# Attention scores of four heads in float32 row tiles of 32, with the maxima turned by TensorE, beside a feed-forward of 4-bit weights

**Profiler page.** How to read it: one execution, slowest core, us unless ns; L and a number is a source line. 1 busy time by engine, 2 the same in 40 slices (tenths; PEclk the granted TensorE clock), 3 DMA queues, 4 the chain that set the end, 5 groups by cost and what they waited for, 6 DMA issues and landing times. The chain is left out here.

```text
span 197.6 us, 2473 instructions; the slowest of 8 cores (190.1 to 197.6 us)
## 1 busy us (share of the span) xinstructions
PE 165.7 (84%) x948; PEld 114.7 (58%) x948; DVE 117.4 (59%) x158; ACT 131.5 (67%) x145; POOL 9.9 (5%) x29
## 2 busy tenths in 40 slices
PE   6399949879889249999995599999999977999950
PEld 6289729665374125666533497777767653778610
DVE  7205796687768940962995995584585672000072
ACT  3049997478965647899999979999999930000000
POOL 8000000000000050000002000000000000000011
PEclk9759985966969955999999979999999996999997
DMA  5899975171880899965017069524120000000002
GB/s 124 247 314 327 346 310 149 37 223 26 211 295 5 160 290 304 388 228 235 3 26 292 0 189 357 152 104 159 37 122 0 0 0 3 0 0 2 0 24 82
DMA packets 7339, 28.50 MB, mean 144 GB/s; under 512 B 992, under 2 KB 1056, under 8 KB 7072
## 3 DMA queue, kind: packets, MB, share of 16 engines
q1 hardware_dynamic: 7200, 28.32, 45.5%
q10 hardware_dynamic: 128, 0.03, 0.1%
HBM read 27.79 MB, written 0.52 MB: 143 GB/s over the span
## 5 line engine op out<-in xcount | busy, mean ns | idle before, releaser
L126 ACT ACTIVATE side<-side 128x1536 f32<-128x1536 f32 (+1 forms) x54 | 64.4, 1193 | 2.3 <-issue 1.6
L132 DVE TENSOR_SCALAR side<-side 128x1536 f32<-128x1536 f32 (+1 forms) x18 | 14.0, 778 | 23.0 <-ACT side L126 23.0
L662 PE MATMUL ps_s<-xt,w_a 128*128 128x256 f32 (+1 forms) x112 | 23.7, 371 | 3.6 <-ACT xt L415 3.6
L662 PEld LDWEIGHTS ps_s<-xt,w_a 128*128 128x128 f32 x112 | 20.3, 209 | 7.9 <-ACT xt L415 4.1
L422 ACT ACTIVATE silu_g<-ps_s 128x256 f32<-128x256 f32 x14 | 5.2, 375 | 23.5 <-PE ps_s L662 23.5
L535 DVE TENSOR_TENSOR hid<-ps_s,silu_g 128x256 f32<-128x256 f32 x14 | 5.8, 419 | 20.6 <-PE ps_s L662 20.6
L126 ACT ACTIVATE side<-w_a 128x768 f32<-128x768 int32 (+1 forms) x10 | 9.6, 961 | 8.6 <-DMA w_a<-q_codes 8.5
L572 PE MATMUL ps_s<-qk_hi,place 128*128 128x256 f32 x32 | 12.6, 402 | 3.2 <-DVE red L447 3.2
L411 ACT ACTIVATE pt<-ps_s 128x768 f32<-128x768 f32 x16 | 12.2, 809 | 4.5 <-PE ps_s L593 4.5
L447 DVE TENSOR_REDUCE red<-ps_s 128x6 f32<-128x768 f32 x16 | 14.7, 952 | 0.4 <-PE ps_s L593 0.4
L662 PE MATMUL ps_s<-xt,w_b 128*128 128x256 f32 x64 | 14.5, 379 | 0.0
(11 more groups left out here) (84 smaller groups left out, 267.1 us busy)
## 6 DMA issues: line engine op xcount, KB each, us to landing
scales<-absmax SPq DMA_DIRECT2D x10, 768.0 KB, 5.6
w_a<-q_codes SPq DMA_DIRECT2D x8, 384.0 KB, 11.0
scales<-absmax SPq DMA_DIRECT2D x8, 384.0 KB, 5.8
w_b<-q_codes SPq DMA_DIRECT2D x4, 768.0 KB, 14.5
w_c<-q_codes SPq DMA_DIRECT2D x4, 768.0 KB, 7.4
wqk<-w_qk SPq DMA_DIRECT2D x4, 512.0 KB, 11.0
w_a<-q_codes SPq DMA_DIRECT2D x2, 768.0 KB, 7.0
wv<-w_t SPq DMA_DIRECT2D x1, 1024.0 KB, 14.9
```

Of the source, the lines that this page charges most:

```text
L126: self.nc.scalar.activation(to, of, ACT.Prelu, bias=bias, scale=scale, alpha=slope).then_inc(self.bent, 1)
L132: self.nc.vector.tensor_scalar(aside, aside, *CLAMP, ALU.max, ALU.min).then_inc(self.clamped, 1)
L662: done = nc.tensor.matmul(gate_up_bank(j)[:, matrix, cols], slots(j)[:, start:start + P], xt[:, k, cols], start=k == 0, stop=k == KT - 1)
```

**Timings so far.**

| What | Value |
|---|---|
| time, three runs | 195.83, 196.78, 206.63 us (median 196.78) |
| profiled execution | span 197.6 us on the slowest core; all cores 190.1 to 197.6 us |
| granted TensorE clock, die 0 / die 1 | 0.924 / 0.916 of full |
| busy: PE, PEld | 165.7 us (84%), 114.7 us (58%) |
| busy: ACT, DVE, POOL | 131.5 us (67%), 117.4 us (59%), 9.9 us (5%) |
| DMA | 28.50 MB, mean 144 GB/s |

**Task.**

```python
# x: (8, 256, 512); H = 32 heads of HD = 16; M = 1792; all float32
q, k, v = (heads(x @ W.T + b) for W, b in ((Wq, bq), (Wk, bk), (Wv, bv)))
scores = einsum('bhqd,bhkd->bhqk', q, k) / sqrt(16)
scores = where(causal, scores, -inf)
x = layernorm(x + (softmax(scores) @ v) @ Wo.T + bo)
# gate, up (1792, 512) and down (512, 1792) are codes 0..15 of a table of 16 values,
# scaled by one absmax for each 64 weights
g, u = x @ Wg.T, x @ Wu.T
x = layernorm(x + (silu(g) * u) @ Wd.T)
```

**Change tried.** Scores are computed for four heads at once (a "quad": heads of even or of odd number in a block of 128 features), each in a row tile of 32 partitions. The operands are plain float32, without the split in parts and without placing matmuls: `plain_q` is the projection with its bias, `stack_k` and `stack_q` are the keys and queries with the neighbouring head's features replaced by zeros and one row for the maximum. The causal mask is added in row tiles too, in 16 bf16 matmuls for a quad. All four banks of scores are one buffer, `ps_s`, in which the 16 jobs (8 by query, 8 by key) follow each other in the order of `KEYED`. The maxima go from the reduction into `spread`, are turned by two TensorE transposes and merged with `plain_q` into `stack_q` by VectorE. Scores by query, by key, projections and weighing are interleaved on TensorE. The output projection and the first gate/up matmuls go by token halves. The stack buffers are smaller, `pt` has its own space, the weight tiles lie in other slots, and the loads and `FILLS` are ordered anew.

```diff
 MT = M // P
-PAIRS = H // 2
-GROUP = PAIRS // KT
+GROUP = 4
+ROWS = P // GROUP
+QUADS = H // GROUP
 CAUSAL = P + L
-ROWS = 2 * GROUP * QT
-
...
-            stack_q = sb("stack_q", [P, PAIRS, L], F32R, heads)
-            stack_k = sb("stack_k", [P, PAIRS, L], F32R, heads)
+            plain_q = sb("plain_q", [P, KT, L], F32, heads)
+            stack_q = sb("stack_q", [P, 2, KT, L], F32, heads)
+            stack_k = sb("stack_k", [P, 2, KT, L], F32, heads)
...
+        with ExitStack() as weighing:
+            pt = sb("pt", [P, 3, GROUP, CAUSAL], F32, weighing)
+        slots_d = sb("w_d", [P, 3, TILE], F32)
...
-        ps_s = [ps(f"ps_s{i}", [P, 2, 512]) for i in range(2)]
+        ps_s = ps("ps_s", [P, GROUP, 512])
...
+            return ps_s[:, first:first + 2]
+
+        quad = ps_s[:, :, 0:CAUSAL]
...
+            for r in range(GROUP):
+                rows = slice(ROWS * r, ROWS * (r + 1))
+                nc.gpsimd.affine_select(out=steps_l[rows], in_=steps_l[rows], compare_op=ALU.not_equal, fill=1.0, base=0,
+                                        pattern=[[ROWS, GROUP], [-1, P]], channel_multiplier=1).then_inc(mask_done, 1)
+                nc.gpsimd.affine_select(out=mask_q[rows], in_=mask_q[rows], compare_op=ALU.is_ge, fill=MASKED, base=0,
+                                        pattern=[[ROWS, GROUP], [-1, P]], channel_multiplier=1).then_inc(mask_done, 1)
+            for r in range(GROUP):
+                rows = slice(ROWS * r, ROWS * (r + 1))
+                nc.gpsimd.affine_select(out=mask_k[rows], in_=mask_k[rows], compare_op=ALU.is_ge, fill=MASKED, base=0,
+                                        pattern=[[-ROWS, GROUP], [1, P]], channel_multiplier=-1).then_inc(mask_done, 1)
+            pool.wait_ge(mask_done, 3 * GROUP)
...
+            for i in range(QUADS):
+                fill()
+                act.wait_ge(st_done, i + 1)
+                if i >= 3:
+                    act.wait_ge(pv_done, i - 2)
+                nc.scalar.activation(pt[:, i % 3], quad, ACT.Exp, scale=HD ** -0.5).then_inc(exp_done, 1)
...
+            def evacuate_q(f):
+                fill()
+                dve.wait_ge(q_done, f + 1)
+                nc.vector.tensor_scalar(plain_q[:, f], ps_x[0][:, 0:L], bqk[:, f, 0:1], None, ALU.add).then_inc(q_summed, 1)
+
+            def stack_keys(f):
+                for a in range(2):
+                    fill()
+                    dve.wait_ge(k_done, f + 1)
+                    nc.vector.tensor_scalar(stack_k[:, a, f], ps_x[1][:, 0:L], own[:, a:a + 1], shift[:, a, f:f + 1],
+                                            ALU.mult, ALU.add).then_inc(stacked, 1)
+
+            def reduce_scores(i):
+                f, a = divmod(i, 2)
+                fill()
+                dve.wait_ge(scores_done, i + 1)
+                nc.vector.tensor_reduce(red[:, f, 1 - a], quad.rearrange("p r (b n) -> p r b n", b=3),
                                         axis=AX_X, op=ALU.max).then_inc(reduced, 1)
 
-            def gather_maxima(f):
-                gs = slice(GROUP * f, GROUP * (f + 1))
-                dve.wait_ge(reduced, GROUP * (f + 1))
-                early, late = (red[:, gs, :, cols].rearrange("p g e t -> p e g t") for cols in (slice(0, 2), slice(0, 3, 2)))
-                nc.vector.tensor_tensor(maxima[:, f], early, late, ALU.max).then_inc(maxima_done, 1)
+            def gather(f):
+                fill()
+                dve.wait_ge(reduced, 2 * f + 2)
+                if f == 0:
+                    dve.wait_ge(ones_set, 5)
+                early, late = (red[:, f][:, :, :, cols].rearrange("p a r t -> p t r a")
+                               for cols in (slice(0, 2), slice(0, 3, 2)))
+                to = spread[:, f].rearrange("p t (r a d) -> p t r a d", r=GROUP, a=2)[:, :, :, :, 0]
+                for t in range(QT):
+                    nc.vector.tensor_tensor(to[:, t], early[:, t], late[:, t], ALU.max).then_inc(gathered, 1)
+
+            def merge(f):
+                for a in range(2):
+                    fill()
+                    dve.wait_ge(turned, f + 1)
+                    nc.vector.scalar_tensor_tensor(stack_q[:, a, f], ps_turn[f][:, 0:L], extra[:, 1 - a:2 - a], plain_q[:, f],
+                                                   ALU.mult, ALU.add).then_inc(merged, 1)
...
+            def normalise_heads(f, cols=slice(0, L)):
+                first, n = cols.start == 0, f + (cols.start > 0)
+                fill()
+                if first:
+                    dve.wait_ge(pv_done, 2 * f + 2)
+                    if f >= 2:
+                        dve.wait_ge(at_done, f - 1)
+                sums = ps_o[f % 2][:, L + cols.start:L + cols.stop]
+                nc.vector.reciprocal(inverses[:, f % 2, cols], sums).then_inc(inverted, 1)
+                fill()
+                dve.wait_ge(inverted, n + 1)
+                nc.vector.tensor_tensor(at_t[:, f, cols], ps_o[f % 2][:, cols], inverses[:, f % 2, cols],
+                                        ALU.mult).then_inc(at_done, 1)
 
...
+            def project_q(f):
+                pe.wait_ge(wqk_loaded[2 * f], 16)
+                if f >= 1:
+                    pe.wait_ge(q_summed, f)
                 for k in range(KT):
-                    if n == 0 and k % (KT // 2) == 0:
+                    if f == 0 and k % (KT // 2) == 0:
...
-            def place_features(f):
-                if f:
-                    pe.wait_ge(reduced, GROUP * f)
-                else:
-                    pe.wait_ge(place_done, 12)
-                for part in range(4):
-                    which, bank, _ = stack_part(4 * f + part)
-                    pe.wait_ge(qk_lo_done, 2 * f + which + 1)
-                    for i in range(2):
-                        for half, source in ((0, qk_hi), (1, qk_lo)):
-                            done = nc.tensor.matmul(bank[:, i], place[:, which, half, 2 * (part % 2) + i].rearrange("p e c d -> p (e c d)"),
-                                                    source[:, f, which], start=half == 0, stop=half == 1)
-                    done.then_inc(placed, 1)
-
...
-            def masked_scores(bank, g, mask, blocks, done_sem):
+            def scores_free(kind, i):
+                before = KEYED.index((kind, i)) - 1
+                if before >= 0:
+                    kind, i = KEYED[before]
+                    pe.wait_ge(reduced if kind == "q" else exp_done, i + 1)
+
+            def masked_scores(blocks, mask, masked, done_sem):
                 for n, (cols, left, left_cols, right, right_cols) in enumerate(blocks):
-                    for e in range(2):
-                        rows = slice(64 * e, 64 * e + 64)
-                        nc.tensor.matmul(bank[:, e, cols], left[rows, g, left_cols], right[rows, g, right_cols],
+                    for r in range(GROUP):
+                        rows = slice(ROWS * r, ROWS * (r + 1))
+                        nc.tensor.matmul(ps_s[:, r, cols], left[rows, left_cols], right[rows, right_cols],
                                          start=n == 0, stop=False)
-                for e in range(2):
-                    cut = bank[:, e, 0:CAUSAL].rearrange("p (b n) -> p b n", b=3)[:, 0:3:2]
-                    done = nc.tensor.matmul(cut, ident_b[:], mask[:], start=False, stop=True)
+                for c in range(GROUP):
+                    for r in range(GROUP):
+                        rows = slice(ROWS * r, ROWS * (r + 1))
+                        cut = quad[:, r].rearrange("p (b n) -> p b n", b=3)[:, 0:3:2, masked(c)]
+                        both = mask[rows, c:c + 1, masked(c)].to_broadcast([ROWS, 2, cut.shape[2]])
+                        done = nc.tensor.matmul(cut, steps_l[rows, c], both, start=False, stop=c == GROUP - 1)
                 done.then_inc(done_sem, 1)
 
-            def scores_by_query(g):
...
+            def scores_by_query(i):
+                f, a = divmod(i, 2)
+                queries, keys = plain_q[:, f], stack_k[:, a, f]
+                pe.wait_ge(q_summed, f + 1)
+                pe.wait_ge(stacked, i + 1)
+                scores_free("q", i)
+                masked_scores(((slice(P, CAUSAL), queries, late, keys, all_), (slice(0, P), queries, early, keys, early)),
+                              mask_q, lambda c: slice(ROWS * c, P), scores_done)
+
+            def scores_by_key(i):
+                f, a = divmod(i, 2)
+                queries, keys = stack_q[:, a, f], stack_k[:, a, f]
+                pe.wait_ge(merged, i + 1)
+                scores_free("k", i)
+                masked_scores(((slice(0, L), keys, early, queries, all_), (slice(L, CAUSAL), keys, late, queries, late)),
+                              mask_k, lambda c: slice(0, ROWS * (c + 1)), st_done)
 
             def turn_maxima(f):
-                pe.wait_ge(v_summed, 2 * min(f + 1, QT))
-                if f >= 2:
-                    pe.wait_ge(rows_copied, f - 1)
-                pe.wait_ge(maxima_done, f + 1)
```

(156 more changed lines are left out.)

329 lines of the change are left out of this document (109 added, 220 removed).

**Predicted.** The attention, mostly TensorE, was taken to set the time up to about 104 us. Gains of 6 us (TensorE), 6 us (DMA wait) and 2 us (first norm), less 3 us (single buffer), made 11 us: 186 us, range 176 to 199.

**Effect.** Run time went down by 13.5%.

| What | Before | After |
|---|---|---|
| time, median of 5 runs | 199.84 us | 169.90 us |
| ratio, with its 95% interval | | 0.8646 (0.8584 to 0.8708) |
| profiled execution, slowest core | 197.6 us | 167.9 us |
| all cores of the profiled execution | 190.1 to 197.6 us | 162.5 to 167.9 us |
| granted TensorE clock, die medians | 0.924 / 0.916 | 0.973 / 0.973 |

The kernel became 27 to 30 us faster, far more than the 11 us that were forecast.

The account below looks back on a forecast made before the run.

Parts of the forecast that it names:

- The placing costs 24.4 us of TensorE.: In the attention: removing the placing matmuls takes 12.6 + 11.8 = 24.4 us of work off TensorE.
- A job of four heads takes 2.5 us, by its weight loads.: In the attention: 1.5 us of float32 loads and 1.0 us of mask loads per job; 16 jobs are 40 us.
- TensorE saves about 6 us.: In the attention: 24.4 us of placing removed against 18 us more for score jobs, about 6 us saved.
- The DMA wait gives 6 us.: In the attention: the maxima no longer go through a DMA, whose wait was 5.7 us; 6 us gained.
- The single buffer loses 3 us, mostly through misfit.: In the attention: each score job waits for its reader; projections and weighing nearly fill the gaps; 3 us lost.
- The last exponential ends near 93 us instead of 100.: End of the attention: with first keys at 16 us and 6 us of misfit, near 93 us instead of 100.
- 2 us for the token halves at the first norm.: At the first norm, behind the attention: working by token halves gains 2 us.
- The feed-forward part gains only by starting sooner.: Feed-forward behind the first norm: TensorE is busy nearly throughout and keeps its work, so only an earlier start gains.
- the first keys at 16 us: Start of the attention: the first keys come at 16 us, a basis for the last exponential near 93 us.
- The rival, that the gaps of the single buffer would hold the clock at half,: In the attention: half clock and VectorE's table steps add 1.2 us per job, 205 us; slower was given 0.15.

**Why the forecast had the right side and less than half the size.**

The main cause of the measured 27 to 30 us: in the kernel before, the attention was a serial chain on TensorE (placing, which are matmuls that spread the heads over rows, then projection, scores, and handing over to their readers), broken by waits after which TensorE went on at half clock. The change makes the chain shorter, takes its longest wait away, and keeps the clock nearly full (die medians 0.973, before 0.924 and 0.916). The largest part that a run shows by itself is the route of the maxima (the row maxima of the scores, brought to their row of `stack_q` by DMA), with the half clock behind it: with these transfers alone taken out of the kernel before, it became 10 to 12 us shorter (184.4 instead of 196.0 us). The other 15 us are read from the traces and not isolated.

Two more numbers bear on it. With all table steps of VectorE and ScalarE (which turn the codes of the feed-forward into weights) taken out of the attention the kernel before needed the same 35 us for its scores by query (24.1 to 58.8 us, against 24.0 to 59.0), so these steps didn't set the pace. And with the four heads of a job put on the same 32 rows, a job of the changed kernel took 3.89 us instead of 1.14, and no core took under 229 us: without row tiles that run side by side the change would have been a loss.

Point by point.

- *"The placing costs 24.4 us of TensorE."* Wrong, and the plainest mistake: the busy times of two groups were added although their matmuls overlap. A placing product is 0.28 us long but the next starts 0.12 us later at full clock, 0.21 at half. From end to end the four placings took 12.8 us on the profiled core, three of them at half clock, and 9.7 us on another core (core 7), with one at half clock. A term of a sum needs the time from start to start, not the mean length times the count.
- *"A job of four heads takes 2.5 us, by its weight loads."* Wrong by more than a factor of two: 1.14 us. The load pace of 64-row tiles was taken for 32-row tiles, whose 16 loads took 0.74 us together and not 1.5, and the loads of products and masks were counted one behind the other. With all heads on one row tile the job took 3.89 us, so running side by side is worth 2.75 us a job. The Trainium skill says of this, in "TensorEngine Tiling (Array Packing)", Key Properties, that different tiles can execute weight loads and matmuls in parallel; the trace agrees, with 1.14 against 3.89 us.
- *"TensorE saves about 6 us."* The two mistakes went opposite ways. By the profiled core it was 22.4 us of jobs and 12.8 us of placing before, and 16 x 1.14 = 18.2 us of jobs after: 17.0 us less. The right side was partly luck: with the placing at its 12.8 us and the job still at 2.5 us, the same sum would have made TensorE about 5 us slower.
- *"The DMA wait gives 6 us."* The wait was right (5.7 us on the profiled core, 4.7 on core 7), and on each of the eight cores it was 3.7 to 6.9 us; its worth was put too small: taking the transfers out gave 10 us or more. On core 7 the wait is followed by about 8 us at a granted clock of 0.50, one of the two levels, 1.2 GHz. The Trainium skill describes a DMA wait as a cause of such a fall ("TensorE: Matmul & The Clock Gate", HAM oscillation — how this bites in real kernels); 4.7 us of waiting and the clock of 0.50 from 62 to 72 us agree.
- *"The single buffer loses 3 us, mostly through misfit."* It lost next to nothing: TensorE waited 6.2 us for readers of scores, 5.9 us before. Projections of 1.8 us fit the reduction of 1.75 us, and 7.7 us of idle products put in front of the changed kernel's jobs by query were not to be seen in the time (168.6 us).
- *"The last exponential ends near 93 us instead of 100."* Both ends were off. On the profiled cores it ended at 95.6 us before and at 75.8 us after, 20 us sooner, where the forecast saw 7 (on core 7 before and core 0 after, 88.1 and 72.7 us, 15 us sooner).
- *"2 us for the token halves at the first norm."* The stage from the last weighing to the second token half's transposes took 11.3 instead of 15.1 us: about 2.5 us less of output projection behind the last weighing, as parts of it now lie ahead, and 1.3 us less of waits. No run takes these two apart from the rest.
- *"The feed-forward part gains only by starting sooner."* Wrong. From the first product behind those transposes to the last `silu` it took 64.2 instead of 70.8 us, for the same work. Before, TensorE waited 2.2 us for a `hid` up to 156.7 us and ran on at half clock, and the clock from 106 to 110 us was 0.56 to 0.59; after, it had neither (1.00 throughout). Some 3 us of this came with the removal of the maxima's transfers alone. The token halves of tile 1 weren't it: without them the changed kernel took 168.1 us.
- *The start.* The forecast set the first keys at 16 us, but its sum has no term for an earlier start. The first scores came 9.9 us sooner, at 12.3 us: three projections ahead of them instead of six (5.4 us), no placing (2.1 us), no half clock in the first projections (about 1.5 us), and a first projection that began 1.4 us sooner, with a first weight load of half the size; small waits take back 0.5 us.
- *The rival, that the gaps of the single buffer would hold the clock at half,* came true in one place only: on core 0 the granted clock was 1.00 in all stretches from 8 to 44 us, and half from 48 to 55 us, where waits for `v` (2.1 us) and for a reduction (1.3 us) follow each other.

What no single run isolates: how the 15 us beyond the maxima's route divide between the shorter jobs, the missing placing, the earlier first scores and the full clock. An estimate from start-to-start times, from the first projection to the last weighing, on core 7 before and core 0 after: 82.1 us became 68.6. TensorE's work at full clock is about 64 us before and 56 after (3 of them output projection that came behind this stretch before), its waits about 11 and 9 us, and the rest, mostly half clock, about 7 and 4 us. But these terms can't be priced one by one, as three runs show. Half of the placing products removed from the kernel before gave nothing (ratio 0.998), as 14 of 16 late placings then ran at half clock, where 2 of 16 had before. A full clock at the start of the kernel before gave nothing either, its 1.2 us being gone by the last reduction. And 7.7 us of products added to the changed kernel cost nothing. TensorE's work, its waits and its clock moved together.

**What to carry to other kernels.**

Price a pipelined matmul by the time from one start to the next, and look in the timeline, not in the mean, before several groups are added. Look at the granted clock behind every wait of TensorE: here a wait of 5 us cost 10, and taking work away from TensorE without closing its waits gave nothing. Try products with a contraction of 16 or 32 rows in row tiles of their own, four beside each other: here a float32 product in two passes then took less of TensorE than spreading the heads by placing matmuls, and one score buffer was enough once other work lay between a product and its reader.

**What the hardware did that was not expected.**

- The granted clock fell to 0.50 while TensorE was busy all the time: 12.00 of 12 us, with the products of one row tile. It also fell when half of the placing products were left out: 14 of 16 late placings of the eight cores ran at half clock, where 2 of 16 had before.
- The order of issue over row tiles made no difference: row tile by row tile, with 2 products or 4 masks in a row on the same 32 rows, a job took 1.16 us instead of 1.14.
- 64 added products of 256 columns cost no time, and the clock from 46 to 70 us, which had been down to 0.57 from 60 to 64 us on the slowest core, was 1.00 with them.
- A small transfer (the maxima of a block, two transfers of 4 KB) landed some 6 us behind its issue while weight loads brought the DMA share from 0.39 to 1.03 (57 to 63 us, core 7), and within 1.7 us at a share of 0.02.
